# Attention's normalising in the token stage, moved from GpSimd to ScalarE and VectorE

## The diff under test

GpSimd no longer normalises attention tiles. ScalarE does three of the four as its last work in a step, as scale times input plus bias; the bias, minus mean times reciprocal deviation, is a new small product on VectorE. VectorE normalises the fourth tile. VectorE's own four feed-forward tiles move from before the attention add to behind the statistics, so that all users of the reciprocal deviation on VectorE stand late in its step. The semaphore of the normalised chunk becomes two.

```diff
+        minus_mr = sb("minus_mr", [P, 4, TT])
...
             def att_transposed(s, k):
                 pe.wait_ge(S["a_normed"], BEGUN + k + 1)
+                pe.wait_ge(S["a_normed_v"], BEGUN + k + 1)
...
+            def normalise(k):
+
+                slot = k % 4
+                act.wait_ge(S["mr_ready"], BEGUN + k + 1)
+                act.wait_ge(S["gram_ready"], BEGUN + max(k - HN_RING + 1, 0))
+                act.wait_ge(S["at_ready"], BEGUN + max(k - HN_RING + 1, 0))
+                tiles = at(k)
+                for i in range(ACT_TT):
+                    last = fn(hn[:, k % HN_RING, i, 0:CH], tiles[:, i, :], ACT.Identity, scale=r[:, slot, i:i + 1],
+                              bias=minus_mr[:, slot, i:i + 1])
+                last.then_inc(S["a_normed"], 1)
...
                 if live(f - 5): quantise_hidden(f - 5)
                 if n is not None: copy_m(n)
+                if live(s - 1): normalise(s - 1)
...
+            def mean_times_rstd(k):
+
+                slot = k % 4
+                dve.wait_ge(S["exp_done"], BEGUN + k + 1)
+                dve.wait_ge(S["a_normed"], BEGUN + max(k - 3, 0))
+                nc.vector.scalar_tensor_tensor(minus_mr[:, slot, :], mv[:, slot, 0:TT, 0], -1.0, r[:, slot, 0:TT],
+                                               ALU.mult, ALU.mult).then_inc(S["mr_ready"], 1)
+
+            def normalise_rest(k):
+
+                slot = k % 4
+                dve.wait_ge(S["gram_ready"], BEGUN + max(k - HN_RING + 1, 0))
+                dve.wait_ge(S["at_ready"], BEGUN + max(k - HN_RING + 1, 0))
+                tiles = at(k)
+                for i in range(ACT_TT, TT):
+                    last = ts(hn[:, k % HN_RING, i, 0:CH], tiles[:, i, :], mv[:, slot, i, 0:1], r[:, slot, i:i + 1],
+                              ALU.subtract, ALU.mult)
+                last.then_inc(S["a_normed_v"], 1)
...
                 if live(f - 5): bias_relu(f - 5)
-                if live(f - 1): normalise(f - 1)
                 if live(f):
                     add_attention(f)
...
                     partial(s, 0, s, "a_pre")
+                if live(s - 1):
+                    mean_times_rstd(s - 1)
+                    normalise_rest(s - 1)
+                if live(f - 1): normalise(f - 1)
...
         @block.gpsimd
         def _(pool):
-            def normalise(k):
-                slot = k % 4
-                pool.wait_ge(S["exp_done"], BEGUN + k + 1)
-                pool.wait_ge(S["gram_ready"], BEGUN + max(k - HN_RING + 1, 0))
-                pool.wait_ge(S["at_ready"], BEGUN + max(k - HN_RING + 1, 0))
-                tiles = at(k)
-                for i in range(TT):
-                    last = nc.gpsimd.tensor_scalar(hn[:, k % HN_RING, i, 0:CH], tiles[:, i, :], mv[:, slot, i, 0:1], r[:, slot, i:i + 1],
-                                                   ALU.subtract, ALU.mult)
-                last.then_inc(S["a_normed"], 1)
...
-                if live(s - 1): normalise(s - 1)
...
+ACT_TT = 3
```

More of the change, by code:

```diff
@@ L1471, in token_stage @@
         names = ("ident_in weights_in ready0 in_ready in_copied w_t w_done bias8 bias_done "
-                 "a_stats f_stats a_pre f_pre log_ready exp_done a_normed at_ready ht_copied gram_ready gram_copied yk_ready yk_copied "
+                 "a_stats f_stats a_pre f_pre log_ready exp_done mr_ready a_normed a_normed_v at_ready ht_copied gram_ready gram_copied yk_ready yk_copied "
                  "vk_ready vk_masked p1_ready p1_copied m_ready m_copied att_w_ready att_ready att_added "
@@ L1718, in rstd @@
                 act.wait_ge(S["a_normed"], BEGUN + min(max(s - 4, 0), ALL_CHUNKS))
+                act.wait_ge(S["a_normed_v"], BEGUN + min(max(s - 4, 0), ALL_CHUNKS))
                 act.wait_ge(S["f_normed"], BEGUN + max(s - 4 - LEAD, 0))
                 fn(r[:, (s - 1) % 4, part], lg[:, s % 2, part], ACT.Exp, scale=-0.5).then_inc(S["exp_done"], 1)
+            def normalise(k):
[8 more added lines that the diff above has]
+                last.then_inc(S["a_normed"], 1)
             def copy_ht(k):
@@ L1875, in _ @@
                     dve.wait_ge(S["a_normed"], BEGUN + max(s - 3, 0))
+                    dve.wait_ge(S["a_normed_v"], BEGUN + max(s - 3, 0))
+                    dve.wait_ge(S["mr_ready"], BEGUN + max(s - 3, 0))
                     whole(s, 0, "a_stats")
@@ L1908, in add_ffn @@
                 nc.gpsimd.tensor_tensor(tiles, tiles, z2[:, k % 2, :, :], ALU.add).then_inc(S["tok_done"], 1)
-            pool.wait_ge(S["ready0"], BEGUN + 1)
             for s in range(LAST_STEP):
                 f = s - LEAD
-                if live(s - 1): normalise(s - 1)
                 if live(f - 7):
```

## What the kernel has to compute

```python
def _ln_t(v, eps=1e-5):
    m = jnp.mean(v, axis=-1, keepdims=True)
    s = jnp.var(v, axis=-1, keepdims=True)
    return (v - m) / jnp.sqrt(s + eps)
...
    t = _to_tokens(x)
    t = t + _L2_attn_ref(_ln_t(t), L2_attn_Wqkv, L2_attn_bqkv, L2_attn_Wff, L2_attn_bff)
    t = t + _L2_ffn_ref(_ln_t(t), L2_ffn_W1, L2_ffn_b1, L2_ffn_W2, L2_ffn_b2)
    # --- layer 3 (conv_attn_hybrid) ---
    t = t + _L3_attn_ref(_ln_t(t), L3_attn_Wqkv, L3_attn_bqkv, L3_attn_Wff, L3_attn_bff)
    t = t + _L3_ffn_ref(_ln_t(t), L3_ffn_W1, L3_ffn_b1, L3_ffn_W2, L3_ffn_b2)
```

## Baseline

| what | value |
|---|---|
| time, median of 3 (lowest, highest) | 3828.71 us (3825.76, 3829.42) |
| profiled execution, its time and its span | 3845.27 us, 3843.5 us |
| busy share of the span | PE 86%, VectorE (DVE) 81%, GpSimd (POOL) 79%, ScalarE (ACT) 58% |
| 3580 to 3620 us, full steps: busy of 40 us | VectorE 39.42, GpSimd 39.45, PE 30.79, ScalarE 26.79 |
| 3780 to 3820 us, no attention chunk left: busy of 40 us | VectorE 30.17, GpSimd 22.66, PE 30.26, ScalarE 30.70 |
| attention's normalising on GpSimd, first and last start | 3421.8 us, 3748.8 us |

### One profiled run, no edit

How to read it: one execution, slowest core, us unless ns; L and a number is a source line. 1 busy time by engine, 2 the same in 40 slices (tenths; PEclk the granted TensorE clock), 3 DMA queues, 4 the chain that set the end, 5 groups by cost and what they waited for, 6 DMA issues and landing times. The chain is left out here.

```text
span 3843.5 us, 47806 instructions
## 1 busy us (share of the span) xinstructions
PE 3307.7 (86%) x11093; PEld 1438.0 (37%) x11093; DVE 3110.5 (81%) x4521; ACT 2219.0 (58%) x3542; POOL 3045.7 (79%) x1670
## 2 busy tenths in 40 slices
PE   6999999998998998999999899899984579977776
PEld 1333333333333333333333333333331243446665
DVE  3888999999999999999999999999995412229995
ACT  4555666665566555566666556655551408856676
POOL 3998999999999999999999999999993000039995
PEclk8999999999999999999999999999997789989998
DMA  4666677777677676667777767666676782330001
GB/s 141 206 200 212 210 216 217 218 218 226 209 221 218 215 224 200 209 212 217 216 219 219 225 209 221 219 214 216 202 220 144 178 200 68 86 102 2 2 26 42
DMA packets 246228, 693.61 MB, mean 180 GB/s; under 512 B 120598, under 2 KB 121688, under 8 KB 194424
## 3 DMA queue, kind: packets, MB, share of 16 engines
q1 hardware_dynamic: 219864, 684.82, 59.1%
q10 hardware_dynamic: 26112, 6.30, 0.7%
HBM read 648.73 MB, written 42.29 MB: 180 GB/s over the span
## 5 line engine op out<-in xcount | busy, mean ns | idle before, releaser
L905 POOL TENSOR_TENSOR m_c_sb<-m_hs,m_c_sb 128x1024 f32<-128x1024 f32 x768 | 1794.0, 2352 | 118.3 <-DVE m_hs L808 73.7
L492 PE MATMUL m_y_ps<-m_c_sb,m_ident 128*128 128x512 f32 x3072 | 1572.7, 619 | 0.0
L808 DVE TENSOR_TENSOR_SCAN m_hs<-m_da,m_carry,m_b_ps 128x512 f32<-128x512 f32 x896 | 1112.3, 1264 | 0.0
L492 PEld LDWEIGHTS m_y_ps<-m_c_sb,m_ident 128*128 128x128 f32 x3072 | 591.3, 198 | 709.7 <-issue 630.2
L808 DVE TENSOR_TENSOR_SCAN m_hs<-m_b_ps,m_carry,m_inflow 128x512 f32<-128x512 f32 x640 | 808.3, 1263 | 0.0
L874 POOL TENSOR_TENSOR m_inflow<-m_du,m_inflow 128x1024 f32<-128x1024 f32 x320 | 753.7, 2355 | 20.3 <-DMA m_inflow<-bc_rows 18.9
L677 ACT ACTIVATE m_b_ps<-m_delta,m_scan_w 128x512 f32<-128x512 f32 x640 | 437.3, 686 | 573.3 <-DVE m_hs L808 573.3
L793 DVE TENSOR_TENSOR m_b_ps<-m_du,m_b_ps 128x512 f32<-128x512 f32 x896 | 608.6, 679 | 150.2 <-PE m_b_ps L506 145.4
L677 ACT ACTIVATE m_da<-m_delta,m_scan_w 128x512 f32<-128x512 f32 x896 | 619.2, 708 | 1.4 <-DVE m_delta L740 0.2
L1888 POOL TENSOR_SCALAR t_hn<-t_tok,t_mv,t_r 128x96 f32<-128x96 f32 x256 | 181.3, 718 | 518.7 <-ACT t_r L1720 518.6
L506 PE MATMUL m_b_ps<-m_b_parts,m_sel 96*128 96x512 bf16 x896 | 354.0, 396 | 188.8 <-DVE m_hs L808 181.7
(11 more groups left out here) (179 smaller groups left out, 3985.3 us busy)
## 6 DMA issues: line engine op xcount, KB each, us to landing
m_c_sb<-bc_rows SPq DMA_DIRECT2D x256, 1024.0 KB, 4.7
m_c_sb<-bc_rows SPq DMA_DIRECT2D x256, 512.0 KB, 6.3
m_inflow<-bc_rows SPq DMA_DIRECT2D x192, 512.0 KB, 5.7
m_inflow<-bc_rows SPq DMA_DIRECT2D x256, 256.0 KB, 7.2
seq<-m_xr SPq DMA_DIRECT2D x32, 384.0 KB, 8.4
c_band<-band_dram SPq DMA_DIRECT2D x96, 112.0 KB, 3.7
m_xa<-in_x SPq DMA_DIRECT2D x16, 384.0 KB, 6.3
m_xr<-in_x SPq DMA_DIRECT2D x16, 384.0 KB, 5.5
```

The lines of the kernel that those rows point to most:

```text
L492: last = mm(y_ps[:], ident[:], c_sb[:, QUAD * (q % C_RING) + slot, :], start=False, stop=(s == QUADS_T - 1 and slot == QUAD - 1))
L808: nc.vector.tensor_tensor_scan(hs[:, u % RING, :], factor, inflow_of, carry[:, u:u + 1], ALU.mult, ALU.add).then_inc(h_ready, 1)
L905: nc.gpsimd.tensor_tensor(c_sb[:, slot + i:slot + i + 2, :], hs[:, u % RING:u % RING + 2, :], c_sb[:, slot + i:slot + i + 2, :], ALU.mult) ...
```

## A guess before measuring

GpSimd, at 5.77 us a step, and VectorE, busy 39.4 of 40 us, were taken as full, with VectorE deciding after the change. Full steps +7, output steps +6 and first steps -2 us sum to +11: 3840 us, range 3812 to 3856.

## Timing with the edit

Change in run time: +0.73%.

The changed kernel takes 3860.11 us (3847.92 to 3864.82) against 3827.41 us for the kernel before: the medians lie 32.7 us apart. The ratio of the runs compared with each other is 1.0073, 95% interval 1.0055 to 1.0092, which is about 28 us.

The account below looks back on a forecast made before the run.

Parts of the forecast that it names:

- slower: Whole kernel: chance 0.44 of becoming slower, against 0.30 faster and 0.26 the same.
- GpSimd would stop setting the step: Full steps: the change takes 2.86 of GpSimd's 5.77 us, so GpSimd no longer sets the step.
- VectorE's new step: Full steps: VectorE needs 5.0 us of own work plus 1.0 of stalls, 6.0 us against 5.77.
- the two holds on two of the five tiles: VectorE, about 3 us into a full step: stalls of about 0.5 and 1.0 us beside GpSimd's second add and cast.
- The full steps: From chunk 7 of the feed-forward half until outputs begin: +0.2 us in each of 33 steps, +7 us.
- The output steps: Steps that write outputs: later tiles delay aggregation and ScalarE's next step by about 0.5 us in 13 steps, +6 us.
- The first twelve steps: First 12 steps, attention alone: GpSimd's 2.7 us a tile set gives way to ScalarE's similar sum, -2 us.
- The prediction's mechanism: Full steps: VectorE stalls beside GpSimd's add and cast, +7 us; output steps: the PE and ScalarE loop, +6 us.

## Review

### Why the prediction was right, and what it missed

Forecast were 3840 us, 3812 to 3856, and "slower" as the likeliest outcome (0.44). The kernel did become slower, by about 28 us where 11 were forecast: the median of 3860 us lies 4 us above the range, and 28 us on the 3827 of the kernel before give 3855, just inside it. The profiles show 18.9 of these us in the token stage, from ScalarE's first logarithm there to the end (441.3 against 422.4); the rest is not traced to the change.

The main cause of the 18.9 us is the place that VectorE's users of the deviation got: behind the statistics and ahead of the aggregation, for which ScalarE's next step waits. With the four feed-forward tiles alone put back ahead of the attention add, and the rest of the split kept, the token stage takes 426.5 us, and the kernel 1.0015 times the time of the one before (0.9993 to 1.0036). The four tiles moved alone (the late order, for short), in the kernel before, cost 25.7 us there, and the kernel takes 1.0063 times as long (1.0035 to 1.0090).

In a regular full step of the changed kernel this place works through holds: VectorE has no gap in its 5.98 us, and in 1.54 of them a late operation stands until GpSimd's add or cast ends. With the tiles back ahead of the add one of the two holds is gone and the step is 5.50 us. But the holds are not what the change added. The kernel before had 1.62 us of them in a step of 5.78, on bias and ReLU; the change moved them and put 0.3 us of new work on top of VectorE's own 4.16.

Nor are holds the only way in which the place costs. With GpSimd's two adds cut to 2 of 96 channels the full steps 19 to 51 fall from 195.3 to 167.5 us in the changed kernel, but from 183.4 to 152.7 in the kernel before. With that cut in both, the change still costs 23.6 us. VectorE's late operations are free there, and it waits 21.2 us in 160 for PE: what sets the step is a loop from PE through VectorE and ScalarE back to PE, which runs through the late operations. How much of these 23.6 us is the order and how much the new work of ScalarE and VectorE is not shown.

Point by point (a step is the time from one of ScalarE's logarithms to the next):

- That GpSimd would stop setting the step was right. It had started its four tiles every 5.77 us without a gap; after the change it waits 82.8 us in 160 for ScalarE's second-layer output. The 2.86 us a step that it lost came back as nothing, because VectorE was just as full before (39.4 of 40 us).
- VectorE's new step was put at 5.0 us of its own work plus 1.0 of holds, 6.0 in all. Measured is 5.98, but the agreement is luck: the own work is 4.44 us (5.98 less the holds), 0.6 under the forecast, and the holds are 1.54, 0.5 over it. The new product (minus mean times deviation, 4 columns) takes 0.82 us from its start to the next operation's instead of 0.06, and the attention tile, the one of four that VectorE normalises, 1.02 instead of 0.24. The own work came out too large because lengths were added up of operations that overlap. The prediction had the two holds on two of the five tiles; in fact the product takes the first, from the add, and the tile the second, from the cast.
- The trace shows these holds as follows: the product has a median of 894 ns beside the add and 145 ns beside the short one, and the attention tile 1102 ns beside the cast and 318 to 324 ns where it does not meet it. The Trainium skill states this mechanism (SBUF — State Buffer, section "Who interferes with whom"): VectorE and GpSimd share a pair of SBUF ports, a VectorE operation with two SBUF inputs contends with a GpSimd operation that reads SBUF, one in a two-port mode contends as well, and whoever comes second blocks for the whole instruction. This case's trace agrees for the add and the cast. It does not agree for GpSimd's normalising tiles of 0.69 us: in the kernel before, VectorE's tiles ran beside them with a median of 318 ns.
- The full steps, 33 by the prediction's count, were forecast at +0.2 us each, +7 us in all. The 32 of them from 19 to 51 cost 11.9: the average step, with the chains that make attention weights every eight steps, is 6.10 against 5.73, not 6.0 against 5.77.
- The output steps were forecast at +6 us, because a later aggregation delays ScalarE. They cost 2.8. In these steps ScalarE's wait at the output copy fell from 12.0 to 4.5 us in 12 copies, so 7.5 us of its new work fell into time in which it had waited.
- The first twelve steps were forecast at -2 us, with ScalarE's work about equal to GpSimd's 2.7. They cost 5.2. This term had the wrong sign: three tiles last 1.18 us on ScalarE, beside its copies and its logarithm, so that a regular step is 2.73 us with ScalarE busy throughout, where the kernel before also had steps of 1.8.
- The filling steps, 12 to 19, in which the feed-forward half starts, were not in the sum. They cost 4.1 us: ScalarE, which works in order, stands at its first attention tile until VectorE's product comes, and that stands behind the attention add, which waits for PE (9.3 us in this stretch). With product and tiles ahead of the add that wait is 0.0, and the stretch takes 32.5 us instead of 37.0.
- The last twelve steps gave back 5.2 us, which were not in the sum either. After the last attention-weight chain, through which PE stood idle about a third of a step, the granted TensorE clock fell in both kernels; in the kernel before it stayed at 0.50 to 0.57, the lower of its two levels or near it, for two further steps of 6.44 and 6.50 us, in the changed one it was back at 1.00 and they took 4.79 and 4.80. Why it rose sooner was not followed. Over the profiles these steps take 63.0 to 69.7 us in the kernel before and its variants and 62.7 to 64.8 in the changed one and its variants, so the 5.2 us are not shown to be the change's.
- The prediction's mechanism was too narrow in one respect. It took the holds for all of the late order's price in the full steps, and used the loop through PE and ScalarE for the output steps alone. The order alone, with GpSimd still normalising, was then expected to cost less than 5 us; it cost 25.7. With GpSimd's adds cut, so that they can't hold much, the late order still costs 0.74 us a step (4.77 to 5.51). What lies between the attention add and the aggregation on VectorE is on the way from PE's attention product to ScalarE's logarithm, and from there to the next products; 1.0 us of tiles that this way does not need was put on it.
- The granted clock has a part in these two numbers. In full steps it averages 0.92 in the kernel before and 0.94 in the changed one, so it does not explain the change itself. But with the order alone it is 0.85, and with the adds cut 0.93 against 1.00; where it stays at 1.00 in both, the late order costs 0.57 us a step and not 0.74. What brought it down was not tested.

What stays open: in the changed kernel, how much of a full step the late order would cost if no operation were ever held. The run with the adds cut was not repeated with the tiles early.

### What to carry to other kernels

Before moving an operation within a queue, ask what waits for the operation behind it: a cheap operation set ahead of the one that another engine awaits lies on that engine's path, even when its own engine has the time. On VectorE, look also at what GpSimd does at that moment; here a product of four columns took as long as GpSimd's whole add (0.89 us beside 0.91). Freeing GpSimd paid nothing while VectorE was as full; count both engines before the change. And when work is cut to test a cause, make the same cut in the kernel before: the changed kernel with short adds looked cured until its base had short adds too.

### What was not expected of the hardware

- A VectorE product of 128x4 elements, 0.14 us when free, lasted 0.89 us beside a GpSimd add of 0.91 us, and 0.97 us in the run where it met the cast of 1.04 us: it ended with GpSimd's operation.
- GpSimd's TENSOR_SCALAR tiles (128x96, 0.69 us each) held VectorE's tiles hardly at all (median 318 ns beside them), its TENSOR_TENSOR and CAST until they ended. VectorE's statistics, which run beside GpSimd's first add after the change, were not held: their mean is 245 ns in both kernels.
- A ScalarE tile of 128x96 with a scale and a bias per partition has a mean of 464 ns, more than its share of a 128x384 copy from PSUM (488 ns for all 384 columns).
